# Graph network on one core: the first block that the gathered tiles may not touch is number 35 in place of 36

## What was changed

`g.untouched` becomes 35 in place of 36. By it `set_up` tests the destinations of the last gathered half-turn, and `ends_by_turn` puts block 35 into turn 32 as its second end; `rest` is 32, 33, 34 in place of 32, 33, 34, 35. In the attention pass, a second end that would stand in the turn in which its group is added goes back to `rest`, so its order stays as it was.

```diff
@@ dense_sizes
-    g.untouched = math.ceil(g.first_dense / P) + 3
+    g.untouched = math.ceil(g.first_dense / P) + 2
@@ dense_attention_pass
+    def group_of(b):
+
+        return 0 if b < g.first_dense // P else min(GROUPS, math.ceil((g.nodes - b * P) / GROUP))
+
     started = {}
     for t, these in by_turn.items():
         started[2 * t + 1] = these[0]
-        if len(these) > 1:
-            started[2 * t] = these[1]
+        for b in these[1:]:
+            if t > group_of(b) * GROUP_TURNS:
+                started[2 * t] = b
+            else:
+                rest = [*rest, b]
     started.update({2 * loops + n: b for n, b in enumerate(rest)})
...
-    def group_of(b):
-
-        return 0 if b < g.first_dense // P else min(GROUPS, math.ceil((g.nodes - b * P) / GROUP))
```

## What the kernel has to compute

```python
def _L2_gnn_ref(x, weight, bias, edge_src, edge_dst, edge_val):
    h = jnp.matmul(x, weight) + bias
    msgs = edge_val[:, None] * h[edge_src]
    return jax.ops.segment_sum(msgs, edge_dst, num_segments=N_NODES)

def _gcn_layer(x, src, dst, ew, W, b, n):        # three times in the fourth layer
    deg = jax.ops.segment_sum(ew, dst, num_segments=n) + 1.0
    dinv = jax.lax.rsqrt(deg)
    norm = dinv[src] * ew * dinv[dst]
    h = x @ W + b
    agg = jax.ops.segment_sum(h[src] * norm[:, None], dst, num_segments=n)
    return agg + h * (1.0 / deg)[:, None]

x = _layernorm(x + _L2_gnn_ref(x, ...), axis=-1)
x = _layernorm(x + _L3_gnn_ref(x, ...), axis=-1)
```

## Where the time went without the edit

| | before |
|---|---|
| median of three runs | 7246.32 us |
| profiled execution, its own time | 7246.78 us |
| its span | 7242.4 us |
| PE busy | 5953.4 us (82%) |
| POOL busy | 5008.0 us (69%) |
| DVE (VectorE) busy | 3644.6 us (50%) |
| ACT (ScalarE) busy | 1516.4 us (21%) |

### Profiler output for the unedited kernel

How to read it: one execution, slowest core, us unless ns; L and a number is a source line. 1 busy time by engine, 2 the same in 40 slices (tenths; PEclk the granted TensorE clock), 3 DMA queues, 4 the chain that set the end, 5 groups by cost and what they waited for, 6 DMA issues and landing times. The chain is left out here.

```text
span 7242.4 us, 116788 instructions
## 1 busy us (share of the span) xinstructions
PE 5953.4 (82%) x29640; PEld 4058.3 (56%) x29640; DVE 3644.6 (50%) x13471; ACT 1516.4 (21%) x4944; POOL 5008.0 (69%) x4600
## 2 busy tenths in 40 slices
PE   3888888886728888867777779997999899989998
PEld 2555555555615555544444446665666566656665
DVE  4444444443536666646776744444344333434555
ACT  2333333332211222213344311111010101010001
POOL 3777778777747777756666656664777677767776
PEclk9788888887869999977777779998999999999998
DMA  8998989984324444435555568885999699979996
GB/s 293 211 192 190 189 193 191 188 186 100 103 87 110 117 116 116 116 99 184 182 174 175 162 216 293 282 283 180 304 309 313 231 309 309 313 232 310 309 315 220
DMA packets 784750, 1521.18 MB, mean 210 GB/s; under 512 B 157736, under 2 KB 485340, under 8 KB 781828
## 3 DMA queue, kind: packets, MB, share of 16 engines
q1 hardware_dynamic: 499828, 974.55, 39.6%
q0 software_dynamic: 282256, 515.62, 30.7%
q10 hardware_dynamic: 2304, 26.74, 0.9%
HBM read 1220.44 MB, written 295.98 MB: 209 GB/s over the span
## 5 line engine op out<-in xcount | busy, mean ns | idle before, releaser
L753 POOL DMA_INDIRECT rows<-gcn_rows,index x1632 | 1628.7, 998 | 605.7 <-issue 467.1
L845 PEld LDWEIGHTS bank<-onehots,rows 128*128 128x128 f32 x8704 | 1158.3, 195 | 637.8 <-issue 502.4
L1995 POOL DMA_INDIRECT support<-rows,index x784 | 1219.1, 1555 | 368.0 <-DMA support<-rows,index 191.2
L845 PE MATMUL bank<-onehots,rows 128*128 128x128 f32 x8704 | 1214.9, 281 | 193.3 <-DMA rows<-gcn_rows,index 119.0
L1295 POOL DMA_INDIRECT rows<-gat_rows,index x784 | 741.7, 946 | 293.9 <-issue 211.3
L1591 POOL DMA_INDIRECT rows<-gat_rows,source x544 | 600.1, 1103 | 404.7 <-PE bank L1726 202.8
L753 POOL DMA_INDIRECT rows<-norm,index x544 | 517.0, 950 | 291.5 <-issue 152.6
L2134 PE MATMUL rows_bank<-x_window,cross 128*128 128x256 f32 x1568 | 653.5, 508 | 74.5 <-ACT cross L2112 73.8
L1384 PE MATMUL bank<-onehots,rows 128*128 128x128 f32 x3136 | 555.1, 300 | 131.9 <-DVE rows L1440 131.4
L893 DVE TENSOR_SCALAR onehots<-iota,half_offset,edge_values 128x128 f32<-128x128 f32 x2176 | 605.7, 358 | 32.3 <-issue 16.7
L860 PE MATMUL dense_bank<-stripped,edge_space 128*128 128x512 f32 x1176 | 563.0, 602 | 13.5 <-issue 13.5
(11 more groups left out here) (373 smaller groups left out, 8998.1 us busy)
## 6 DMA issues: line engine op xcount, KB each, us to landing
alpha<-matrix SPq DMA_DIRECT2D x483, 512.0 KB, 4.3
matrix<-matrix SPq DMA_DIRECT2D x448, 512.0 KB
matrix<-zeros SPq DMA_DIRECT2D x196, 512.0 KB
edge_space<-gcn_rows SPq DMA_DIRECT2D x588, 128.0 KB
source_row<-in_src_flat SPq DMA_DIRECT2D x198, 256.0 KB, 5.4
dst_row<-in_dst_flat SPq DMA_DIRECT2D x68, 512.0 KB
support<-zeros ACTq DMA_DIRECT2D x16, 1632.0 KB, 28.4
rows<-gcn_rows,index POOLq DMA_INDIRECT x1632
```

What stands on the lines that cost most here:

```text
L753: nc.gpsimd.indirect_dma_start(rows[:, k, :], None, table, bass.IndirectOffsetOnAxis(ap=index[:, k:k + 1], axis=0),).then_inc(gathered[k], 16)
L845: done = nc.tensor.matmul(by_chunk(banks[h])[:, c, :], rows[:, k, c * P:(c + 1) * P], onehots[:, k, :], start=first and c == 0, stop=final ...
L1995: nc.gpsimd.indirect_dma_start(support[k % COPIES], bass.IndirectOffsetOnAxis(ap=index[:, k // HALF, k % HALF:k % HALF + 1], axis=0), rows ...
```

## Measured

The edit hardly moved the run time (-0.18%).

| | before | after |
|---|---|---|
| median of 22 runs each | 7246.42 us | 7233.02 us |
| ratio, 95% interval | | 0.9982 [0.9975, 0.9989] |
| profiled execution, its own time | 7246.78 us | 7237.18 us |
| its span | 7242.4 us | 7235.6 us |
| PE busy | 5953.4 us | 5926.6 us |

A forecast was written before the change was run, and what follows sets the result against it. Left-over blocks run serially at each dense pass's end, and GpSimd's gathers pace turns 32 and 33. Tails give 23.3 us, the first pass costs 1.5, attention 0: 7246.3 - 21.8 = 7224.5 us, 8 in 10 between 7215 and 7235.

The forecast's parts named there:

- Faster by over 0.2%: Whole kernel: a gain of more than 14.5 us, given a chance of 0.84.
- within 0.2%: Whole kernel: a time within 0.2% (14.5 us) of before, given a chance of 0.13.
- What the tails (the stretches behind the turns) give: End of the four dense passes: one left-over block out of each removes 10.57 + 2 x 3.92 + 4.87 = 23.3 us.
- What turn 32 costs in the last pass and the two middle ones: Turn 32, last and ScaledBlock passes: the second end fits into idle time beside GpSimd's gathers, costing 0.
- What turn 32 costs in the first pass: WeightedBlock pass: two ends of 10.57 us fill a 20 us turn, pushing turn 33 back 1 to 3 us, counted 1.5.
- the way to a slower kernel: Turns 32 and 33: second end delays buffer release, GpSimd pauses, 8 us lost a pass, about 7255 us; slower 0.03.

## Review

### Why the prediction was right in its range and wrong in one term

The measured outcome: moving the end of one block from behind the turns of each dense pass into the last turn but one took 13.4 us off 7246.42 us, ratio 0.9982 [0.9975, 0.9989]. The forecast was 7224.5 us, between 7215 and 7235, so 21.8 us less; 7233.02 us lies in the range, in its slow part. "Faster by over 0.2%" was given 0.84; the gain is 0.18%, so the less likely "within 0.2%", given 0.13, came true.

Main cause: behind the turns nothing else runs, so each left-over block costs its full length there, and in three of the four passes turn 32 waited for gathered tiles and had idle time to take it. In the last pass VectorE idled 7.06 us in that turn; with the block moved, turns 32 and 33 took 39.60 us together, 40.41 us before, and the stretch behind them fell from 20.08 to 15.23 us. In the first pass there was no such room: its stretch behind the turns fell by 9.91 us, turns 32 and 33 grew by 6.84 us, and the pass got only 2 to 3 us shorter.

Point by point:

- **What the tails (the stretches behind the turns) give.** The forecast put it at 23.3 us: 10.57 in the first pass, 3.92 in each of the two middle ones, 4.87 in the last, read as the distance between two left-over blocks. The stretches behind the turns fell by 9.91, 4.70, 4.18 and 4.85 us, together 23.6 us. This held.
- **What turn 32 costs in the last pass and the two middle ones.** The forecast was 0. Turns 32 and 33 together changed by -0.81 us in the last pass and by -1.06 and -0.99 us in the middle ones. This held, and so did its reason: in the middle passes TensorE waited for gathered tiles (0.91 us ahead of one group of matmuls in turn 32), and VectorE idled 4.39 and 2.62 us ahead of the first addition of turn 33.
- **What turn 32 costs in the first pass. This is the step that failed.** The forecast reckoned that GpSimd's gathers, one per 1.25 us, make a turn of 16 x 1.25 = 20 us, that two ends just fill it, and counted 1.5 us. The 20 us were taken over from the last pass. In the first pass turn 32 took 15.07 us before the change: no matmul in it waited for a gather, and the chain of the end set its length (VectorE idled 4.50 us for the end's matmuls); with two ends it took 21.14 us, and turn 33, which had two already, went from 17.91 to 18.68 us. The term is 6.8 us, 5.3 us more than counted. Turn 33's 0.77 us may be the clock's: the mean granted clock of TensorE in it was 1.00 before and 0.92 after.
- **That the chain sets it, not the gathers.** With the block moved in the first pass alone, turn 32 took 20.98 us, with it moved in all passes but the first 15.27 us. With GpSimd freed from waiting for index copies, turn 32 stayed at 21.53 us; with eight one-hot tiles made ahead of the second end, in the same work otherwise, it fell to 18.08 us. Of these 3.06 us less, 1.54 us arose ahead of the moved tiles, where TensorE's clock was 1.00 in that trace and 0.84 with the full change, so some 1.5 us are the moved tiles' own. The chain goes to and fro between VectorE and TensorE, each working through its program in order: the one-hots of turn 33 started at 4982.79 us, behind the second end's last addition at 4982.19 us. The Trainium skill, "PSUM — Partial Sum Buffer", section "Engine vs sequencer instructions", says that the queues of ScalarE, VectorE and GpSimd are strictly first in, first out, and that matmuls start and complete in program order; by that rule an end which waits holds everything written behind it, and these traces agree, some 1.5 us coming off the turn for a change of VectorE's order alone.
- **That the way to a slower kernel stays shut.** The forecast named one: GpSimd is held by buffers that come free late, in all four passes. In the last pass turns 32 and 33 did not grow. In the first, GpSimd did pause (1.00 and 0.82 us, for index copies; 1.02 us in turn 32 before the change too), but its last gather was issued 14.97 us ahead of the addition that closes the gathered part, so the pauses cost nothing there.

Over all traces taken, with the block moved in a pass or not: the first pass took 807.94 and 806.69 us against 810.20 and 810.59 us; the middle ones 729.5 us (mean of eight) against 734.2 us (mean of four); the last, to its final store's issue, 727.0 us (mean of four) against 732.2 us (mean of two), 5.1 us less unrounded. That makes 3.1 + 2 x 4.7 + 5.1 = 17.6 us, inside the interval of 8 to 18 us but 4 us over the median's 13.4 us. What becomes of these 4 us stays open: in six traces of programs that do the same work ahead of the first dense pass, that pass began anywhere between 4228.41 and 4241.90 us, so a difference of this size can't be assigned. The gain fell short of the forecast by 8.4 us: the failed step explains 5.3 us of it, and the rest is not explained by any one term.

### What to carry to other kernels

Work that runs alone behind a pipelined loop costs its full latency, and moving it into the loop is worth that latency less what the turn that takes it grows by (10 less 7 us in the first pass, 4.85 us less nothing in the last). Look for idle time in that very turn of that very pass: here four passes share one loop, and the same turn was paced by gathers in one (20.4 us) and by the chain of one block's steps in another (15.1 us). Where a turn is paced by a chain, put independent work of an in-order engine (the next turn's one-hots, some 1.5 us here) into the chain's waits before more chain is added. And look at the granted clock before a difference of 1 or 2 us between two traces is put down to an edit.

### What was not expected of the hardware

- From the issue of the last store to the end of the span it took 3.69 us in the trace of before, and 6.99, 6.59, 6.92, 6.63 and 6.81 us in the five others, the one with the last pass unchanged (6.59 us) among them. So one trace of before made the last pass look as if it had gained 1.7 us and not 5.
- The four matmuls ahead of the last addition of turn 32's first end took 1.91 us in one trace and 1.03 us in another, with TensorE's clock at the lower level in the one and at the full one in the other. TensorE's two waits just ahead, 1.18 and 0.4 us, were the same to 0.01 us. So 1.54 us of the 3.06 us by which turn 32 of the first pass differed between the two traces arose ahead of the eight one-hot tiles that were moved.
